# Five matmuls of ones ahead of the first x in a two-layer mixture kernel

**Trace summary.** How to read it: one execution, slowest core, us unless ns; L and a number is a source line. 1 busy time by engine, 2 the same in 40 slices (tenths; PEclk the granted TensorE clock), 3 DMA queues, 4 the chain that set the end, 5 groups by cost and what they waited for, 6 DMA issues and landing times.

```text
span 131.0 us, 2033 instructions
## 1 busy us (share of the span) xinstructions
PE 110.3 (84%) x704; PEld 89.3 (68%) x704; DVE 87.4 (67%) x227; ACT 71.2 (54%) x139; POOL 53.1 (41%) x39
## 2 busy tenths in 40 slices
PE   0892753793669799999996999999999999999991
PEld 0792532282457676779985876878767767899991
DVE  1488999999997968669955216999975764000331
ACT  3334499969857763143295011679955939801100
POOL 7020099999999998599900021030000000000000
PEclk9999677579986999999999999999999999999999
DMA  3939999400000000000000000000000000000022
GB/s 104 267 93 362 347 290 292 133 0 0 5 3 0 0 0 0 5 0 0 0 5 0 0 0 0 3 0 5 0 0 0 0 0 5 0 0 0 8 77 80
DMA packets 7981, 6.82 MB, mean 52 GB/s; under 512 B 786, under 2 KB 6692, under 8 KB 7972
## 3 DMA queue, kind: packets, MB, share of 16 engines
q1 hardware_dynamic: 7808, 6.63, 17.1%
q10 hardware_dynamic: 164, 0.07, 0.2%
HBM read 6.18 MB, written 0.52 MB: 51 GB/s over the span
## 4 chain that ended last, share of the span: by engine, by line
PE 54%; DVE 31%; ACT 6%; issue 4%; DMA 3%; SPq 0%; DVEq 0%; ACTq 0%
PE ps L1369 5%; PE ps L1411 5%; PE ps L1398 5%; PE ps L1378 5%; DVE stat L884 3%; PE ps L1328 3%; PE ps L1350 3%; PE ps L1329 3%; DMA x_sb<-in_x_dram 3%; DVE conv L877 2%; DVE xql L973 2%; DVE xTs L873 2%; PE ps L1220 2%; PE ps L1223 2%; DVE xTs L877 2%
## 5 line engine op out<-in xcount | busy, mean ns | idle before, releaser
L495 POOL TENSOR_SCALAR permT<-slotrow,slot_id 128x1024 fp32r<-128x1024 f32 x8 | 23.0, 2890 | 2.2 <-PE ps L1223 2.2
L485 POOL TENSOR_SCALAR perm<-iota_s,route 128x1024 fp32r<-128x1024 f32 x4 | 11.4, 2864 | 9.2 <-DVE route L847 9.2
L1069 DVE SCALAR_TENSOR_TENSOR dispT<-ps,rowsum,xn 128x128 f32<-128x128 f32 x8 | 2.8, 351 | 15.8 <-PE ps L1411 15.8
L1052 DVE TENSOR_REDUCE rowsum<-ps 128x1 f32<-128x512 f32 x16 | 11.0, 689 | 3.2 <-PE ps L1357 2.2
L679 ACT ACTIVATE hsq<-ps,rowsum 128x512 f32<-128x512 f32 x16 | 11.1, 696 | 1.6 <-DVE rowsum L1052 1.4
L485 POOL TENSOR_SCALAR permT<-iota_s,route 128x1024 fp32r<-128x1024 f32 x4 | 11.3, 2841 | 0.0
L1369 PEld LDWEIGHTS ps<-ident,hsq 128*128 128x128 f32 x64 | 7.9, 141 | 3.8 <-issue 1.9
L1184 PE MATMUL ps<-ident,hr 128*128 128x128 f32 x32 | 5.9, 313 | 5.0 <-ACT hr L582 5.0
L501 POOL TENSOR_TENSOR stat<-stat,neghalf 128x2 f32<-128x2 f32 x4 | 2.8, 704 | 18.0 <-DVE stat L1007 18.0
L1369 PE MATMUL ps<-ident,hsq 128*128 128x128 f32 x64 | 9.6, 273 | 0.2 <-issue 0.2
L1184 PEld LDWEIGHTS ps<-ident,hr 128*128 128x128 f32 x32 | 3.8, 153 | 6.9 <-ACT hr L582 6.7
(11 more groups left out here) (214 smaller groups left out, 293.4 us busy)
## 6 DMA issues: line engine op xcount, KB each, us to landing
wkey<-in_L_cond_w_key_dram SPq DMA_DIRECT2D x1, 2048.0 KB, 8.2
x_sb<-in_x_dram SPq DMA_DIRECT2D x2, 256.0 KB, 3.2
w_sb<-in_L_ffn_w_dram SPq DMA_DIRECT2D x2, 256.0 KB, 4.0
v<-in_L_ffn_w_dram SPq DMA_DIRECT2D x2, 256.0 KB, 10.0
out_dram<-dispT SPq DMA_DIRECT2D x4, 128.0 KB, 1.8
se<-n_L_ffn_slot_embeds_dram SPq DMA_DIRECT2D x1, 256.0 KB, 2.9
w<-in_L_cond_weight_dram ACTq DMA_DIRECT2D x1, 64.0 KB, 2.5
wr<-in_L_cond_w_recept_dram SPq DMA_DIRECT2D x1, 64.0 KB, 2.7
```

Of the source, the lines that this page charges most:

```text
L485: pool.tensor_scalar(one_hot(t), iota_s[:, :], route[:, 3, t:t + 1], None, ALU.is_equal)\
L495: pool.tensor_scalar(permT[:, j, :], slotrow[:, :], slot_id[:, j:j + 1], None, ALU.is_equal)\
L1052: dve.tensor_reduce(rowsum[:, 0, u:u + 1], bank(u % 4), X, ALU.max, negate=True)\
```

**Timings so far.**

| what | value |
|---|---|
| time, median of 3 runs | 132.83 us (132.24 to 133.24) |
| time of the profiled execution, and its span | 132.77 us, 131.0 us |
| TensorE busy | 110.3 us, 84% of the span |
| VectorE, ScalarE, GpSimd busy | 67%, 54%, 41% |
| chain that ended last | TensorE 54%, VectorE 31%, ScalarE 6%, issue 4%, DMA 3% |
| granted TensorE clock, mean | 0.946 |
| granted clock at half | about 14.4 to 17.7, 21.4 to 28.0 and 38.4 to 41.7 us |

**Reference program.**

```python
x = x + L0_ffn(L0_cond(x, cond, w0))
x = x + L1_ffn(L1_cond(x, token_ids, cond, ...), ...)
# L0_cond: x * ys, times w0, scaled by d = rsqrt(ys^2 @ w0^2)
# L0_ffn : quantised x @ w1, depthwise convolution, silu, quantised @ w2
# L1_cond: tokens sent to 16 experts by their ids, relu^2, back, times a sigmoid gate
# L1_ffn : soft mixture: logits of x and 512 slots, softmax both ways,
#          slots -> gelu(slots @ v1) @ v2 -> combined per token
```

**Change tried.** Three matmuls of the 128 by 128 tile of ones by itself are put in front of TensorE's first transpose, as soon as the ones are written, and two more behind it. They write a part of bank 7 of PSUM that nothing reads.

```diff
@@ -1074,9 +1074,17 @@
         def _(pe):
             mm = nc.tensor.matmul
             turn = nc.tensor.transpose
+            def keep_clock(count):
+
+                for _ in range(count):
+                    mm(bank(7)[:, 2 * P:3 * P], ones[:, :], ones[:, :], start=True, stop=True)
+
+            pe.wait_ge(const_ready, 1)
+            keep_clock(3)
             pe.wait_ge(const_ready, 6)
             pe.wait_ge(cond_in, 16)
             turn(bank(6)[:, 0:B], crows[:, :], ident[0:B, 0:B]).then_inc(condT_ready, 1)
+            keep_clock(2)
             for b in range(B):
                 pe.wait_ge(x_in[b], 16)
                 for i in range(TB):
```

**Effect.** Change in run time: -0.71%.

The change took 131.49 us (median of 22 runs, 131.08 to 133.28) against 132.54 us before (median of 22, 131.49 to 134.03). The ratio is 0.9929, with a 95% interval of 0.9903 to 0.9955: about 0.94 us faster.

A forecast was written before the change was run, and what follows sets the result against it. Where the change acts, nothing was taken to be bound by TensorE; x and VectorE set the order. With 0 us added on the path and no clock gain expected, the forecast was 132.5 us, range 131.0 to 133.4 us.

The forecast's parts named there:

- The granted clock was full from the start to about 14.4 us: At the kernel start: the clock was full whether TensorE worked or not, so the five matmuls could raise nothing there.
- The sum on the path is 0 us: At 1 to 3 us: the added matmuls lie in TensorE's idle time and add 0 us to the path setting the end.
- The 0.29: At the start: a 128 by 128 block costs at most 0.29 us, so three matmuls end by 2.0 us, two by 3.2.
- The first two half-clock stretches: Up to 28 us: the chain of waits runs through VectorE, so TensorE's half clock costs next to nothing.
- The third: Half clock at 39 to 40 us, where the chain passes through TensorE for 2.67 us: costs about 1.2 us.
- The strongest way to the other side: Starting TensorE 1.3 us earlier shifts the clock changes; the third low stretch goes, giving 131.2 us; chance of faster 0.26.

**Why the prediction was right in its range and wrong in its reason.**

The main cause is the work of the five matmuls at the start: with them TensorE is at full clock near 5.7 us, ahead of the products with w0 and with the diagonal at 6 to 8.5 us, which lie on the path. Without all five in place TensorE came to full clock later in every profile, between 7.4 and 19.4 us, so it did the transposes of x and most or all of those products at half clock. In two profiles with the five, one of the change and one with further matmuls later on, the way from the product ahead of them (w0 squared by ys) to ScalarE's dvec, which waits for them, took 2.49 us in both. In six profiles without the five whole and in place it took 2.72 to 3.53 us, 3.10 us on average. That is 0.61 us. Not all of it lasts: from the same product to VectorE's w2t near 25 us it was 19.31 us on average with the five and 19.80 us without, so 0.49 us, about half of the 0.94 us measured. Each profile is one execution, of six different kernels in the second group, so these sizes are estimates.

It is not the instructions (cut to one column each they gave a ratio of 0.9987), nor any work of TensorE (the same five at about 11 us gave 0.9997), and a part of it gave nothing clear of noise (the first three alone 0.9982, the last two alone 0.9974). What about the work of the five counts stays open. It is not just the lack of a pause: with the last two alone TensorE worked from 2.25 us on with no pause longer than about 0.1 us, and was at half clock until near 11.9 us.

Point by point:

- "The granted clock was full from the start to about 14.4 us, so the five have nothing to raise in their own stretch." This is the step that failed. The record reads 1.00 until the clock first changes its level in it; the durations said half. Four transposes of x took 1.12 us, as four did at a recorded 0.50 later on, against 0.66 us at 1.00. The first four products with w0 took 1.85 us and the second four 1.14 us. And it matters there: the change acts where nothing waits for TensorE, but what it speeds up, from 4.86 to 8.70 us, was on the chain of waits.
- "The sum on the path is 0 us." What is added does lie almost all in idle time, but it is longer than forecast: the first three take 1.65 us together and the last two 1.22 us, not 0.29 at most each. The 0.29 was read from transposes of x, which leave one record each; a product of ones by ones leaves two, and takes about 0.55 us at half clock. They end at 2.7 and 4.0 us, and not by 2.0 and 3.2; the first transpose of x is moved by 0.20 us. It costs nothing, because the second half of x is taken up at 4.87 us, where it was at 4.86. The gain on the same path was missing from the sum.
- "The first two half-clock stretches cost next to nothing." Not contradicted, but not quite nothing. From dvec to w2t the chain took 16.62 to 16.64 us in five profiles where the first such stretch began between 14.3 and 15.7 us, 16.80 and 16.84 us with the five, where it began near 12.5 us, and 17.06 us in the profile at half clock until 19.4 us. That is how the 0.35 us at dvec became 0.19 us at w2t in the profiled pair. No profile is without the second stretch.
- "The third costs about 1.2 us." Its mechanism was right, its size a little low: from w2t to dispT the chain took 31.47 and 31.48 us with a half-clock stretch at 38.3 to 41.7 us, and 30.03 to 30.09 us in six profiles without it there, so 1.4 us. Seven matmuls put in near 34 and 37 us, with the start unchanged, gave 0.9937 (0.9899 to 0.9976), and their profile has no such stretch.
- "The strongest way to the other side: the third stretch goes, 131.2 us." The time was close, 131.49 us, and in the profiled pair the stretch is indeed gone, with 1.42 of the pair's 1.61 us. But a pair is two executions, and where the clock falls differs with the execution. With the seven matmuls in both kernels the change still gave a ratio of 0.995, some 0.7 us, which points to another source for most of its gain, though with three executions it is not clear of noise.

What stays open is how the 0.94 us divide between the two. The eight profiles add up: each span is, to 0.1 us, 129.4 us, plus what w2t comes later than the 25.18 us of the change, plus what the way from w2t to dispT takes beyond 30.05 us. In the six without the five at the start the two terms are 0.65 and 0.49 us on average, but these are six kernels and not six executions of the one before, and in one of them x landed 0.55 us later, which is in the 0.65. That the early term alone can reach the whole is likely from five of the 43 executions of the kernel before: their record has a mean clock of 0.997 to 1.000, so it holds no stretch at half as long as the late one (3.4 us would take 0.013 off the mean), and their spans are still 130.9 to 131.1 us. On the other side, six of all 22 executions of the change have spans of 130.4 to 130.9 us where the other 16 have 129.3 to 129.7, a distance about the price of the late stretch; none of the six has a trace here. If the change makes that stretch rarer, it would account for the rest, but how often the kernel before has it could not be counted from spans, which mix both prices.

The forecast of 132.5 us was 1.0 us too high. The range of 131.0 to 133.4 us held the time because a rival was priced into it, and that rival stood for the loss of the late stretch, not for the early clock: that it fit so closely is in part luck.

**What to carry to other kernels.**

At the start of a kernel, compare like instructions with each other before believing a recorded clock: a group that takes 1.85 us first and 1.14 us later tells the level. If TensorE idles until its first input and its first products lie on the path, idle work from the first constant up to that input can pay; test the parts, since here neither three nor two of the five did anything that showed. Where a price depends on when the clock changes, look at the spans of many executions before putting a gain down to a place in one pair of profiles.

**What the runs showed of the hardware that was not expected.**

The record of the granted clock read 1.00 over at least the first 12 us of every profile here, although TensorE started at half clock in each. The rise came near 5.7 us in both profiles with all five, and near 7.5, 8.9 and 19.4 us in three profiles with the very same program start; in the last of these the record reads 1.00 up to 22.8 us. A half-clock stretch cost 1.4 us at 38.3 to 41.7 us and less than 0.1 us at 35.5 to 38.9, 35.9 to 39.3 or 36.2 to 39.6 us.
